# In layer 2 of a decoder kernel, the value product is put directly behind the scores, ahead of the projection of keys and values

## The chip, the cores and the metric

The kernel runs on one core of one Trainium2 chip. The metric is the device time of one execution in microseconds (us), as a median over several executions; smaller is better. TensorE (PE in the profile) does the matrix products, VectorE (DVE) and ScalarE (ACT) take results out of PSUM and do softmax and norms, GpSimd (POOL) does part of the elementwise work, and SyncE (SP) issues the transfers. The engines run side by side, each through its own list of instructions in order, and meet through semaphores.

## What is computed

One decoder block over 8 sequences of 128 tokens with 512 features, all in float32, in three layers with a layer norm behind each:

```python
x = _layernorm(x + attn(x, w_qkv, w_o))             # layer 1: causal self attention, 32 heads, 8 KV heads of 128
x = _layernorm(x + xattn(x, ctx, Wq, Wk, Wv, Wo))   # layer 2: cross attention, see below
x = _layernorm(x + ffn(x, ...))                     # layer 3: gated, quantised + low rank weights

def xattn(latents, context, Wq, Wk, Wv, Wo):
    kv = concatenate([context, latents], axis=1)    # 256 keys for each sequence
    q = rms_norm(latents @ Wq); k = rms_norm(kv @ Wk); v = kv @ Wv
    probs = softmax(q @ k.T / sqrt(128))            # 4 query heads share one KV head
    return (probs @ v) @ Wo
```

## The kernel before

**Precision.** Each float32 operand is split in a high part (rounded, names ending in H, written by ACT) and a low part (the rest, names ending in L, mostly by DVE), and each product is three matmuls: high by high, high by low, low by high.

**Tiling.** Each attention layer is a chain of 64 steps (`STEPS`): 8 head groups `g` (4 query heads and their KV head) by 8 sequences `b`, with `s = 8 g + b`. Groups 1 to 6 run in a hardware loop whose body is 8 steps; the first and the last group are written out. Every engine has a function `step(a, g, b)` (`a` is 0 for layer 1 and 1 for layer 2), which lists that engine's work of the step by hand. This order is what the change touches: no planner stands behind it.

**One step of layer 2 on PE**, in the order of the list:

- `scores(1, g, b)`: queries by keys for step `s`, 12 matmuls of 256 columns (L553). It waits for the split queries and keys, and for the exponentials of step `s - 1`, which read the same PSUM banks.
- `project_kv(1, g, b)`: keys and values for step `s + 3`, from context and latents, 24 matmuls of 256 columns (L519) into bank 7; it raises `kv_done`.
- `weigh_values(1, s - 2, b - 2)`: the value product of step `s - 2`, 6 matmuls of 512 columns (L579) into bank 4; it waits for the split probabilities (`dve_p`), two halves with three matmuls each, and for the values (`dve_v`) and the emptied bank (`dve_o`); it raises `pv_done`.
- `project_q_heads(g, b)`: queries of step `s + 3`, 12 matmuls of 512 columns (L479).
- `project_out(1, g, b)`: output projection of step `s - 2`, 12 matmuls of 512 columns (L594); it waits for the split outputs (`dve_o`) of that same step.

So the value product and the output projection of one step `s - 2` stand in the same step, and between them ACT takes the high part of the outputs (`high_outputs`, tile OH, L734) and DVE the low part (`low_outputs`, tile OL, L972).

**ACT in a step of layer 2**: split queries and keys of `s + 1` (QH, KHL), four exponentials (L837), `high_outputs` of `s - 2` (waits for `pv_done`), `high_new_values` of `s + 3` (waits for `kv_done`; writes the values, which the profile names QH because they lie in the second half of that tile, then kraw and two squares, L787 to L791), at `b == 4` the split of the next group's key and value weights (wkH), then the high parts of the probabilities of `s - 1` (PH), four squares of the queries (L861, which wait for DVE's turn of the queries), and at `b == 4` the split of the next group's query weights (wqH, four pieces).

**DVE in a step of layer 2**: maximum of the scores (L1114), nbias (L1119), low parts of queries and keys, reciprocal of the sums, OL, low part of the new values, at `b == 4` wkL, the turns of probabilities, queries and keys (L1069, L1078, L1082), the low parts of the probabilities of `s - 1` (PL, two pieces), the residual (L1034), and at `b == 4` two pieces of wqL; POOL does the other two. The probabilities themselves go out to DRAM and back in another layout (`send_p`, `fetch_p` on SP's queue) between the turn and PH.

The last three steps of layer 2 have no further keys, values or queries to project, and the value products of steps 61 to 63 stand elsewhere in the list.

Of the kernel before, what the change touches and what calls it, by code (L numbers as in the profile page):

```python
# [76 lines left out]
def need(eng, sem, count):  # L77

    if isinstance(count, int) and count <= 0:
        return  # L80
    eng.wait_ge(sem, count)


def peeled(g):

    return isinstance(g, int)


def live(g, b, shift):

    return not peeled(g) or 0 <= B * g + b + shift < STEPS


def build(nc, t):
    with ExitStack() as top:
# [174 lines left out]
        def by_pe(a, s):  # L270

            return a == 1 and isinstance(s, int) and BY_PE <= s < STEPS

        def by_dma(a, g, b, shift):

            return live(g, b, shift) and not (peeled(g) and by_pe(a, B * g + b + shift))
# [18 lines left out]
        def q_live(a, g, b):  # L295

            return live(g, b, 4)

        def v_slot(a, b):

            return b % (4 if a == 0 else B)
# [157 lines left out]
        def _(pe):  # L459
            def parts(lH, lL, rH, rL):  # L460
                return ((lH, rH), (lH, rL), (lL, rH))
# [37 lines left out]
            def project_kv(a, g, b):  # L499

                ahead = AHEAD[a]
                sn = B * g + b + ahead
                bb_ = (b + ahead) % B
                if bb_ == 0:
                    pe.wait_ge(dve_wkv, g + (b + ahead) // B + G * a + 1)
                need(pe, dve_v[a], sn)
                if a == 0 and peeled(g) and sn == 0:
                    pe.wait_ge(dve_x, NC)
                if a == 1 and peeled(g) and sn == 0:
                    pe.wait_ge(pool_c, 2 * NC)  # L510
                    pe.wait_ge(dve_v[0], STEPS)
                tiles = ((xH, xL),) if a == 0 else ((cH, cL), (xH, xL))
                for j, (sH, sL) in enumerate(tiles):
                    if a == 1 and peeled(g) and sn < B and j == 1:
                        pe.wait_ge(dve_lnt, sn + 1)
                    for c in range(NC):
                        tok = slice(bb_ * S, (bb_ + 1) * S)
                        for i, (l, r) in enumerate(parts(sH[:, c, tok], sL[:, c, tok], wkH[:, c, :], wkL[:, c, :])):
                            mm = pe.matmul(ps[:, B_P1, j * 2 * HD:(j + 1) * 2 * HD], l, r,  # L519
                                           start=c == 0 and i == 0, stop=c == NC - 1 and i == 2)  # L520
                mm.then_inc(kv_done[a], 1)
# [7 lines left out]
            def scores(a, g, b):  # L529
                s = B * g + b  # L530
                half, tok = (b // 4 if a == 0 else 0), slice((b % 4) * S, (b % 4 + 1) * S)
                if a == 1:
                    pe.wait_ge(dve_q[1], s + 1)
                elif b % 4 == 0:
                    pe.wait_ge(dve_q[0], s + 4)
                pe.wait_ge(dve_k[a], s + 1)
                need(pe, dve_add if a == 0 else act_exp[1], s)
                if a == 1 and peeled(g) and s == 0:
                    pe.wait_ge(dve_add, STEPS)
                n = S * (a + 1)  # L540
                for h in range(HPG):
                    out = ps[:, B_S + h // 2, h % 2 * 256:h % 2 * 256 + 256]
                    if a == 0:


                        pe.matmul(out, QH[:, half, h, tok], KHL[:, b % 2, :, 0:n], start=True, stop=False,
                                  skip_group_check=True)
                        mm = pe.matmul(out[:, 0:n], QL[:, half, h, tok], KHL[:, b % 2, 0, 0:n], start=False, stop=True,
                                       skip_group_check=True)
                    else:  # L550
                        for i, (l, r) in enumerate(parts(QH[:, half, h, tok], QL[:, half, h, tok],
                                                         KHL[:, b % 2, 0], KHL[:, b % 2, 1])):
                            mm = pe.matmul(out, l, r, start=i == 0, stop=i == 2)  # L553
                mm.then_inc(sc_done[a], 1)

            def turn_probs(s):

                pe.wait_ge(pool_p[1], s + 1)
                if s == BY_PE:
                    pe.wait_ge(act_q[1], STEPS)  # L560
                    pe.wait_ge(dve_lnt, B)
                else:
                    pe.wait_ge(dve_p[1], 2 * s)
                for j in range(2):
                    for h in range(HPG):
                        mm = pe.transpose(ps[:, B_T + j, h * S:(h + 1) * S], pr[:, h, j * S:(j + 1) * S], ident[:, :])
                mm.then_inc(pt_done, 1)

            def weigh_values(a, s, b):

                if a == 0 and isinstance(s, int) and s == 0:
                    pe.wait_ge(dve_q[0], 5)
                vH, vL = (v[:, v_slot(a, b)] for v in values[a])
                pe.wait_ge(dve_v[a], s + 1)
                need(pe, dve_o[a], s)
                for j in range(a + 1):
                    pe.wait_ge(dve_p[a], (a + 1) * s + j + 1)
                    for i, (l, r) in enumerate(parts(vH[:, j], vL[:, j], PH[j][:, :], PL[j][:, :])):
                        mm = pe.matmul(ps[:, B_O, :], l, r, start=j == 0 and i == 0, stop=j == a and i == 2)  # L579
                mm.then_inc(pv_done[a], 1)  # L580

            def project_out(a, g, b):
                s = B * g + b
                if a == 0 and peeled(g) and s == 2:
                    pe.wait_ge(dve_q[0], 6)
                par = b % 2
                pe.wait_ge(dve_o[a], s - 1)
                need(pe, dve_y[a], s - 2)
                for h in range(HPG):
                    if b == 2:  # L590
                        pe.wait_ge(dve_wo if h < 2 else pool_wo, 2 * (g + G * a) + h % 2 + 1)
                    tok = slice(h * S, (h + 1) * S)
                    for i, (l, r) in enumerate(parts(OH[:, par, tok], OL[:, par, tok], woH[:, h], woL[:, h])):
                        mm = pe.matmul(ps[:, B_Y, :], l, r, start=h == 0 and i == 0, stop=h == HPG - 1 and i == 2)  # L594
                mm.then_inc(o_done[a], 1)
# [33 lines left out]
            def step(a, g, b):  # L629
                s = B * g + b  # L630
                tail = a == 1 and peeled(g) and s >= STEPS
                if live(g, b, 0):
                    scores(a, g, b)
                if tail and live(g, b, -2):
                    project_out(a, g, b)
                if a == 1 and peeled(g) and BY_PE < s <= STEPS:
                    turn_probs(s - 1)
                if a == 1 and live(g, b, 3):
                    project_kv(1, g, b)
                if by_dma(a, g, b, -2):  # L640
                    weigh_values(a, s - 2, b - 2)
                if a == 1 and live(g, b, 3):
                    project_q_heads(g, b)
                early_kv = a == 0 and peeled(g) and s == -2
                if early_kv:
                    project_kv(0, g, b)
                if a == 0 and q_live(0, g, b):
                    project_q(g, b)
                if peeled(g) and s in NORM_TURN[a]:
                    turn_norm(NORM_TURN[a][s])  # L650
                if a == 0 and live(g, b, 1):
                    turn_keys(g, b)
                if a == 1 and peeled(g):
                    for c in FF_EARLY.get(s, ()):
                        turn_x2(c)
                if a == 0 and live(g, b, 2) and not early_kv:
                    project_kv(0, g, b)
                if live(g, b, -2) and not tail:
                    project_out(a, g, b)
                if a == 1 and peeled(g) and by_pe(1, s - 1):  # L660
                    weigh_values(1, s - 1, b - 1)
                if a == 1 and peeled(g):
                    for c in FF_LATE.get(s, ()):
                        turn_x2(c)

            pe.wait_ge(id_ok, 1)
            for i in range(WARM_UP):
                pe.transpose(ps[:, B_P1, i % 4 * P:(i % 4 + 1) * P], ident[:, :], ident[:, :])
            steps(pe, step, STEPS + 2)


# [780 lines left out]
```

## Time and profile before

| | us |
|---|---|
| median of 3 runs | 1489.47 |
| lowest and highest | 1485.85, 1489.65 |
| the profiled execution | 1488.66 |
| its span in the trace | 1486.8 |
| around the span (1488.66 - 1486.8) | 1.9 |

| engine | busy us | share of the span |
|---|---|---|
| PE | 1404.5 | 94% |
| DVE | 1070.2 | 72% |
| ACT | 846.8 | 57% |
| POOL | 571.2 | 38% |

Layer 1 lies at about 0 to 590 us of the span, layer 2 at about 590 to 1390 us and layer 3 behind it. Busy time counts a matmul from its start to its modelled end; since matmuls overlap in the pipeline, the distance from one start to the next is what a matmul costs in a stream. The trace gives for each instruction its start, its duration, and in brackets how long the engine stood idle before it and what released it. The granted clock is 1.00 at full speed (2.4 GHz) and 0.50 at the lower level (1.2 GHz).

### The profile page before, as it was taken

The page shows a single profiled execution, that of the slowest core. Times are in us where ns is not written, and L with a number is a line of the kernel's source. Part 1 is how long each engine was busy: PE and PEld are TensorE (multiplying, and loading weights), DVE is VectorE, ACT ScalarE, POOL GpSimd, SP SyncE. Part 2 cuts the span into 40 slices and gives each one's busy share as a digit, 9 for nine tenths or more (in the row PEclk, how much of TensorE's full clock was granted, in tenths as well). Part 3 has the DMA queues.
Part 4 walks back from the last instruction along what each step waited for, and adds up shares of the span by engine and source line. Part 5 has one row for each costly group of instructions (what it writes and reads, how often), then busy time and mean ns, then how long its engine had stood idle before and what let it go on. Part 6 is the DMA issues. An engine that isn't in the chain of part 4 may idle for free.

```text
span 1486.8 us, 25664 instructions
## 1 busy us (share of the span) xinstructions
PE 1404.5 (94%) x7746; PEld 1199.4 (81%) x7746; DVE 1070.2 (72%) x1887; ACT 846.8 (57%) x2881; POOL 571.2 (38%) x898
## 2 busy tenths in 40 slices
PE   8999999999999997889999999999999999996898
PEld 6888888888888885778888888888888888884666
DVE  5767777777777777567677776777767777785877
ACT  4544555454545454466676666666667676664552
POOL 1313232323323244344354444544444444442454
PEclk9999999999999999999999999999999999998999
DMA  6233323333333343365766757667566675654001
GB/s 233 79 114 85 115 80 118 85 106 85 106 92 102 90 133 99 104 191 138 209 182 180 205 157 215 178 193 202 161 202 187 194 206 158 177 163 153 22 1 57
DMA packets 156424, 206.42 MB, mean 139 GB/s; under 512 B 17627, under 2 KB 114395, under 8 KB 154163
## 3 DMA queue, kind: packets, MB, share of 16 engines
q1 hardware_dynamic: 156339, 205.51, 46.8%
q8 instruction: 26, 0.43, 0.1%
q14 instruction: 59, 0.48, 0.1%
HBM read 129.42 MB, written 76.02 MB: 138 GB/s over the span
## 4 chain that ended last, share of the span: by engine, by line
PE 44%; issue 26%; DVE 12%; POOL 9%; ACT 5%; DMA 2%; SPq 1%; POOLq 0%; DVEq 0%; ACTq 0%
PE ps L594 12%; PE ps L519 10%; PE ps L479 9%; POOL pr L1314 6%; PE ps L579 5%; PE ps L553 5%; ACT pr L837 2%; PE ps L699 2%; POOL pr L1312 2%; DVE nmax L1114 1%; POOL wqL L1291 1%; DVE wqL L972 1%; POOL woL L1291 1%; DVE OL L972 1%; DMA rawq<-in_wq 1%
## 5 line engine op out<-in xcount | busy, mean ns | idle before, releaser
L1312 POOL TENSOR_TENSOR pr<-pr,rsum 128x128 f32<-128x128 f32 (+1 forms) x128 | 69.2, 541 | 699.5 <-DVE rsum L1040 699.5
L594 PE MATMUL ps<-woH,OH 128*128 128x512 f32 x512 | 209.3, 409 | 47.8 <-DVE OL L972 41.9
L837 ACT ACTIVATE pr<-ps,nbias,qsc 128x256 f32<-128x256 f32 x256 | 141.2, 562 | 121.1 <-DVE nbias L1119 120.5
L734 ACT ACTIVATE OH<-ps 128x512 fp32r<-128x512 f32 x128 | 76.8, 600 | 226.9 <-PE ps L579 225.9
L594 PE MATMUL ps<-woL,OH 128*128 128x512 f32 x512 | 205.7, 402 | 0.0
L594 PE MATMUL ps<-woH,OL 128*128 128x512 f32 x512 | 204.5, 399 | 0.0
L1314 POOL TENSOR_SCALAR pr<-pr,rsum 128x128 f32<-128x128 f32 (+1 forms) x384 | 182.5, 491 | 0.0
L594 PEld LDWEIGHTS ps<-woH,OH 128*128 128x128 f32 x512 | 99.2, 194 | 77.1 <-DVE OL L972 48.1
L1069 DVE STREAM_TRANSPOSE pT<-pr 128x512 f32<-128x512 f32 (+1 forms) x125 | 121.1, 969 | 55.8 <-POOL pr L1314 54.7
L519 PE MATMUL ps<-wkH,xH 128*128 128x256 f32 x512 | 150.0, 293 | 4.0 <-DVE wkL L972 2.6
L972 DVE TENSOR_TENSOR PL<-PT,PH 128x512 fp32r<-128x512 f32 x186 | 122.9, 687 | 33.7 <-ACT PH L734 33.7
L519 PE MATMUL ps<-wkH,xL 128*128 128x256 f32 x512 | 144.6, 282 | 0.0
L519 PE MATMUL ps<-wkL,xH 128*128 128x256 f32 x512 | 144.6, 282 | 0.0
L833 ACT ACTIVATE pr<-sc_b,nmax 128x128 f32<-128x128 f32 x256 | 99.7, 392 | 65.3 <-DVE nmax L1111 65.3
L734 ACT ACTIVATE PH<-PT 128x512 fp32r<-128x512 f32 x186 | 112.3, 650 | 22.4 <-DMA PT<-turned_p 21.3
L861 ACT ACTIVATE ps<-ps 128x128 f32<-128x128 f32 x256 | 67.8, 265 | 97.5 <-DVE qkT L1078 97.5
L1040 DVE RECIPROCAL rsum<-sums 128x4 f32<-128x4 f32 x128 | 22.7, 177 | 135.3 <-ACT pr L837 82.1
L972 DVE TENSOR_TENSOR OL<-ps,OH 128x512 fp32r<-128x512 f32 x128 | 87.9, 686 | 44.3 <-ACT OH L734 44.3
L594 PEld LDWEIGHTS ps<-woH,OL 128*128 128x128 f32 x512 | 99.6, 194 | 22.1
L594 PEld LDWEIGHTS ps<-woL,OH 128*128 128x128 f32 x512 | 99.6, 195 | 17.8
L1034 DVE TENSOR_TENSOR acc<-ps,acc 128x512 f32<-128x512 f32 x128 | 87.9, 687 | 28.7 <-PE ps L594 26.1
L519 PEld LDWEIGHTS ps<-wkH,xH 128*128 128x128 f32 x512 | 97.6, 191 | 11.7 <-DVE wkL L972 5.1
(170 smaller groups left out, 4185.1 us busy)
## 6 DMA issues: line engine op xcount, KB each, us to landing
turned_p<-pT SPq DMA_DIRECT2D x244, 128.0 KB, 2.3
PT<-turned_p SPq DMA_DIRECT2D x61, 512.0 KB, 3.6
turned_qk<-qkT SPq DMA_DIRECT2D x256, 96.0 KB, 2.0
QKt<-turned_qk SPq DMA_DIRECT2D x64, 384.0 KB, 3.5
rawq<-in_wq SPq DMA_DIRECT2D x64, 256.0 KB, 3.4
rawko<-in_wo SPq DMA_DIRECT2D x16, 1024.0 KB, 6.9
turned_p<-pT SPq DMA_DIRECT2D x256, 64.0 KB, 1.8
PT<-turned_p SPq DMA_DIRECT2D x64, 256.0 KB, 2.7
```

The source lines that it names most:

```text
L479: mm = pe.matmul(ps[:, B_P0, :], l, r, start=c == 0 and i == 0, stop=c == NC - 1 and i == 2)
L519: mm = pe.matmul(ps[:, B_P1, j * 2 * HD:(j + 1) * 2 * HD], l, r, start=c == 0 and i == 0, stop=c == NC - 1 and i == 2)
L553: mm = pe.matmul(out, l, r, start=i == 0, stop=i == 2)
L594: mm = pe.matmul(ps[:, B_Y, :], l, r, start=h == 0 and i == 0, stop=h == HPG - 1 and i == 2)
L734: return act.activation(out, src, ACT.Copy, scale=scale)
L833: x = act.activation(pr[:, h, 0:S], sc_b[:, h * S:(h + 1) * S], ACT.Exp, bias=nmax[:, h:h + 1], accum_out=sums[:, h:h + 1])
L837: x = act.activation(pr[:, h, :].rearrange("p (j k r) -> p k j r", j=2, k=4), keys, ACT.Exp, bias=nbias[:, h:h + 1], scale=qsc[:, b % 2, h ...
L972: return dve.tensor_tensor(out, src, f32(hi), ALU.subtract)
L1034: dve.tensor_tensor(acc[:, bb_, :], ps[:, B_Y, :], acc[:, bb_, :], ALU.add).then_inc(dve_y[a], 1)
L1069: dve.transpose(pT[:, 0:HPG * n].rearrange("p (k m c) -> p k m c", k=4, c=32), (pr[:, :, 0:S].rearrange("p h (k r) -> p k h r", r=32) if a ...
L1312: pool.tensor_tensor(pr[:, 0, 0:n], pr[:, 0, 0:n], rsum[:, 0:1].to_broadcast([P, n]), ALU.mult)
L1314: x = pool.tensor_scalar(pr[:, h, 0:n], pr[:, h, 0:n], rsum[:, h:h + 1], 1.0, ALU.mult, ALU.mult)
```

## The change

In PE's list of a step, the two lines that issue the value product of step `s - 2` go in front of the two lines that issue the projection of keys and values of step `s + 3`. Layer 1 keeps its order, because there the projection of keys and values stands further down in the list. No other engine's list, no wait and no buffer is changed.

```diff
                     project_out(a, g, b)
                 if a == 1 and peeled(g) and BY_PE < s <= STEPS:
                     turn_probs(s - 1)
+                if by_dma(a, g, b, -2):
+                    weigh_values(a, s - 2, b - 2)
                 if a == 1 and live(g, b, 3):
                     project_kv(1, g, b)
-                if by_dma(a, g, b, -2):
-                    weigh_values(a, s - 2, b - 2)
                 if a == 1 and live(g, b, 3):
                     project_q_heads(g, b)
```

## Rows read from the trace of the kernel before

**Rows 1.** Windows: stretch, each engine's busy us, granted clock, DMA share, GB/s.
```profile
690.00:1300.00 610.00, 596.97 (x3473) 525.25 (x3472) 443.31 (x771) 408.99 (x1480) 277.23 (x450) 0.99 0.65 187
```

**Rows 2.** Waits, 690 to 1300 us: us in total, times, longest.
```profile
PE ps L594 <- DVE OL L972: 13.0, 7, 1.9
```

**Rows 3.** Timeline of an ordinary step: start us, duration us, engine, line, idle before.
```profile
900.48 0.28 PE L553 MATMUL ps<-KHL,QL 128*128 128x256 f32 x1
...
900.80 1.23 DVE L1114 TENSOR_REDUCE nmax<-ps 128x4 f32<-128x1024 f32 x1 [0.74 <-PE ps L553]
...
904.63 0.39 PE L579 MATMUL ps<-PH,QL 128*128 128x512 f32 x1
...
905.06 0.60 ACT L734 ACTIVATE OH<-ps 128x512 fp32r<-128x512 f32 x1 [0.50 <-PE ps L579]
...
905.55 0.38 ACT L734 ACTIVATE QH<-ps 128x256 fp32r<-128x256 f32 x1
...
909.18 1.25 DVE L972 TENSOR_TENSOR PL<-PT,PH 128x512 fp32r<-128x512 f32 x2
```

**Rows 4.** Timeline, PE, the next ordinary step: first matmul of each part.
```profile
910.35 0.40 PE L553 MATMUL ps<-KHL,QH 128*128 128x256 f32 x2
...
911.78 0.28 PE L519 MATMUL ps<-wkH,cH 128*128 128x256 f32 x1
...
914.66 0.40 PE L579 MATMUL ps<-PH,QH 128*128 128x512 f32 x1
...
916.05 0.39 PE L479 MATMUL ps<-wqH,xH 128*128 128x512 f32 x1
```

**Rows 5.** Timeline, steps b = 4 and 5 of one group: ACT and DVE.
```profile
868.43 0.20 ACT L837 ACTIVATION_READ_ACCUMULATOR pr<-ps,nbias,qsc 128x1 f32 x1
...
869.15 0.60 ACT L734 ACTIVATE OH<-ps 128x512 fp32r<-128x512 f32 x1 [0.51 <-PE ps L579]
...
869.64 0.38 ACT L734 ACTIVATE QH<-ps 128x256 fp32r<-128x256 f32 x1
...
874.81 0.26 ACT L861 ACTIVATE ps<-ps 128x128 f32<-128x128 f32 x1 [2.01 <-DVE qkT L1078]
...
875.02 1.25 DVE L972 TENSOR_TENSOR PL<-PT,PH 128x512 fp32r<-128x512 f32 x2
...
877.62 2.56 DVE L972 TENSOR_TENSOR wqL<-rawq,wqH 128x512 fp32r<-128x512 f32 x2 [0.74 <-ACT wqH L734]
```

**Rows 6.** Timeline, all engines, step b = 5 and the start of step b = 6.
```profile
883.73 0.60 ACT L734 ACTIVATE OH<-ps 128x512 fp32r<-128x512 f32 x1
...
888.25 1.25 DVE L972 TENSOR_TENSOR PL<-PT,PH 128x512 fp32r<-128x512 f32 x2
```

**Rows 7.** Chain that ended last: output projections behind three stalls (start us, us).
```profile
659.66 5.49 PE ps L594 x12
...
791.65 4.60 PE ps L594 x12
...
885.10 3.04 PE ps L594 x12
```

**Rows 8.** Windows behind four stalls; the column ahead of the last two is the clock.
```profile
699.80:703.00 3.20, 3.20 (x11) 2.62 (x10) 3.20 (x6) 1.82 (x10) 1.99 (x3) 0.50 0.47 116
885.10:888.50 3.40, 3.40 (x17) 2.88 (x18) 2.77 (x5) 1.80 (x9) 3.24 (x7) 1.00 0.07 17
658.80:665.40 6.60, 5.74 (x15) 4.63 (x16) 4.68 (x8) 4.32 (x19) 4.32 (x8) 0.50 0.90 292
602.60:606.00 3.40, 3.37 (x17) 2.88 (x18) 0.55 (x1) 0.00 (x0) 0.00 (x1) 1.00 0.33 80
```

**Rows 9.** Timeline, PE: the stall at 602.63, and two in the entry to layer 2.
```profile
602.63 0.50 PE L594 MATMUL ps<-woH,OH 128*128 128x512 f32 x1 [1.61 <-DVE OL L972]
...
651.04 0.47 PE L579 MATMUL ps<-PH,QH 128*128 128x512 f32 x1 [0.48 <-DVE PL L972]
...
659.66 0.80 PE L594 MATMUL ps<-woH,OH 128*128 128x512 f32 x1 [4.23 <-DVE OL L972]
```

## The prediction

> **What bounds the kernel now.** I read the windows first. From 690 to 1300 us, nearly all of layer 2, PE is busy in 596.97 of 610.00 us, DVE in 443.31, ACT in 408.99 and POOL in 277.23 [rows 1]. So PE sets the pace here, and putting its work in another order can bring back only what PE loses to waits or to a low clock, 13.03 us of idle time in this stretch. The view of waits says where the idle time is: one entry holds 13.0 us, the first matmul of the output projection waiting for OL, 7 times, up to 1.9 us [rows 2]. It is once in each of the seven groups that refill their weights, always at b = 5. In every other step PE goes from part to part without a gap: scores 911.78 - 910.35 = 1.43 us, keys and values 914.66 - 911.78 = 2.88, value product 916.05 - 914.66 = 1.39 [rows 4]. ACT does wait for the value product in such a step, 0.50 us [rows 3], but nobody waits for ACT there; that idle time is free, and removing it brings nothing by itself.
>
> **The change, part by part.**
>
> *The matmuls.* None is added or removed: 6 of the value product and 24 of the projection change places in 59 steps (s = 2 to 60 of layer 2). In layer 1 the moved lines are already in the wanted order, and in steps 61 to 63 there is nothing to project. The order of columns (256 behind 512 and so on) occurs at other seams already and leaves no gap there, as 12 scores of 256 behind the 512 wide output projection take 1.43 [rows 4]. I price the new seams at zero. The nearest row bounds them at the difference of one wide and one narrow matmul start, 1.39/6 - 2.88/24 = 0.11 us in 59 steps, 6.5 us either way, but I take zero since both kinds of seam run at the plain pace, and keep only 0.02 of it (1.2 us) for the range.
>
> *The value product comes 2.88 us earlier.* It now needs PL of its step 2.88 us earlier. In an ordinary step the two pieces of PL run from 909.18, 1.25 us, to 910.43 [rows 3]; the value product will want the first at 911.78 and the second three matmuls (0.69) later, at 912.47 [rows 4]: 2.0 us in hand. Behind a group's stall it is less. At b = 6, PL ends at 889.50 [rows 6] and the second piece is wanted at 885.10 + 3.04 + 1.43 + 0.69 = 890.26 [rows 4, 7]: 0.8 us. At b = 5 it is least: PL runs 875.02 to 876.27 [rows 5], and going back from the output projection at 885.10 by the stall of 1.86 and the three parts (2.77, 1.39, 2.88, the first of them 12 wide matmuls at 1.39/6), scores end at 876.2, or up to 0.3 before it, as the idle time is counted from the modelled end of a matmul. The second piece is wanted at 876.6 to 876.9, so some 0.3 us are in hand, and 0.5 more by what follows. Behind a wait there would stand the projection of keys and values and that of the queries, but their step's output projection stands 1.86 us anyway, so a short wait there costs nothing. I price the wait at zero.
>
> *The projection of keys and values comes 1.39 us later*, and so does `kv_done`, on which ACT's new values wait. What ends on time? A 256 wide matmul releases its reader 900.80 - 900.48 = 0.32 us behind its start, a 512 wide one 905.06 - 904.63 = 0.43 us [rows 3]. The last matmul of the projection will start 0.12 us before the queries do, at 915.93, and release ACT at 916.25. Today the last one of the value product starts at 915.82 and releases OH at the same 916.25, and the new values follow 905.55 - 905.06 = 0.49 us behind OH [rows 3]. So the new values are taken 0.49 us earlier than now, although their matmuls end later, and OH no longer waits for PE, but follows directly on the last exponential. Every later instruction of ACT's list in that step can move up by 0.49. The projection of the queries and the output projection keep their places on PE. No transfer is moved; SP, POOL and DVE keep their lists, and a probability tile is asked for no earlier than PL is.
>
> *What that does at b = 4 and 5.* Follow the stall back from OL at the output projection of b = 5 [rows 5, 6]: OH at 883.73 directly behind the exponentials, these behind nbias and the maximum, this behind wqL on DVE (877.62, which stood 0.74 for wqH), wqH on ACT behind the squares of the queries, these (874.81, stood 2.01) for the turn of the queries on DVE, the turns behind wkL, which takes the low part of wkH, and wkH in ACT's list behind the new values (869.64), these behind OH at 869.15, which stood 0.51 us for the value product. Every link waits for the one before, so the chain starts on PE. With the change OH can start right behind the last exponential (its sum is read from 868.43), at about 868.53, and the new values at 869.15 instead of 869.64: 0.49 us gained, carried through the chain. The output projection of b = 5 stands 1.86 - 0.49 = 1.37 us. Seven stalls: 7 x 0.49 = 3.4 us. Bounds: 0 if something unseen in the chain is as late (7 x 0), and 869.15 - 868.53 = 0.62 us each if `kv_done` turned out not to hold it, 4.3 us.
>
> *The clock behind these stalls.* Behind three of the seven stalls the granted clock is 0.50, that is 1.2 GHz [rows 8] (one of them, at 699.8, is shown; the others are at 791.9 and 1252.7), behind the other four it is 1.00 [rows 8] (885.1 is shown). PE had worked without a gap until each stall. The price stands in the chain: 4.60 us for the twelve matmuls against 3.04 [rows 7], 1.56 us. All three: 4.7 us. Would a stall of 1.37 us still be followed by the low level? The longest one that is clearly shorter, 1.61 us at 602.63, is not [rows 8, 9], and I find none shorter in the trace that is. So I take all 4.7 us as gained, with 0 as the other end.
>
> The Trainium skill, TensorE: Matmul & The Clock Gate, section "A second HAM failure mode: psum-queue depth-cycling", says that short pauses between groups of matmuls, if they come often, are enough to swing the clock between its two levels. By it the seven pauses, as many as now and still above a microsecond, would go on costing their 4.7 us. The trace agrees that short pauses can do it (three of seven at 1.86 us), and does not show it for shorter ones.
>
> *The entry into layer 2.* At s = 2 the value product waits for PL until 651.04 [rows 9]; today the projection of keys and values runs ahead of it in that time, afterwards it stands behind it and PE is idle some 3.4 us longer. That pushes keys, values and queries by 2.88 us. But the output projection of that step stands 4.23 us for OL, which hangs on wo's split, the maximum and the exponentials, not on PE [rows 9]; 4.23 - 2.88 = 1.35 us of cover remain. So this wait costs nothing. The low clock that today lies from 658.8 to 665.4 [rows 8] costs 5.49 - 3.04 = 2.45 us [rows 7], all of it uncovered. The longest pause will now be the earlier one, ahead of 651.04, so the same loss should fall on work that has 1.35 us to spare: 1.35 us gained. Bounds 0 and 2.45.
>
> *Sum.* 1488.66 - 3.4 - 4.7 - 1.35 = 1479.2 us for an execution like the profiled one. The median of the three runs is 1489.47, 0.8 us above the profiled one; so 1480.0.
>
> **Rivals.**
>
> *The low clock stays* (by the page above, or because it does not care for half a microsecond). Then only the stalls shrink, and perhaps the entry: 1489.5 - 3.4 - 0 to 1.35, that is 1484.7 to 1486.1. For it: the low level follows only three of seven equal stalls, so chance has a part in it, and the lowest run of before (1485.85) is 3.6 us below the median. Against it: no low clock behind any shorter stall.
>
> *The chain does not move.* The 0.5 us of ACT vanish at the next wait, for instance because the turn of the queries or a weight piece is late by itself. Nothing is gained at the stalls, and the clock behind them stays: 1488 to 1489.5. Against it: each bracket in rows 5 names the link before.
>
> *Slower: the value product waits behind the scores.* If PL comes later than the scores end, PE stands, and with it the 24 matmuls of keys and values and the 12 of the queries, and nothing hides that in a step without a stall. It decides from the point where PL is over 2.0 us later than in rows 3 in ordinary steps, or 0.8 us at b = 6. If PL were 2.2 us late throughout (a slow return of the probabilities from DRAM), some 50 steps would lose 0.2 us each, 10 us, against 3.4 gained: 1496. Against it: PL's start follows DVE's own list, not a transfer, and that list moves earlier.
>
> *It does not do what it says* is excluded for layer 2; only the exit is untouched.
>
> **How the numbers follow.** Forecast (stalls shorter, low clock gone behind most) 0.62, 1480.0, its own spread 1477 to 1483. Low clock stays 0.23, 1484.7 to 1486.1. Chain does not move 0.11, 1489. Slower 0.04, 1496. The range reaches from 1476 (4.3 at the stalls, 4.7 behind them, 2.45 at the entry and 1.2 from the seams, 12.7 in all, off 1489.5) to 1486.5, which takes in the first rival; about 0.18 is left out. A difference of 0.3%, 4.5 us, is about what a measurement of this kernel can tell from no change, so faster means below 1485.0: the forecast and a third of the first rival, 0.70. Within: the rest of it and the second, 0.26. Slower 0.04.
>
> **What would show it.** In the new profile OH in an ordinary step has no bracket with L579, and the new values' piece stands at most 0.1 us for L519. The wait of the output projection for OL is still there 7 times, at 1.3 to 1.4 us, with 1.00 as the clock behind it. The projections keep 2.88 us and the value product 1.39, with no wait for PL but at s = 2, where it grows to some 3.5 us, while the 4.23 us falls to about 1.3. The prediction is wrong if a wait of L579 for PL appears in the loop, or if the stalls keep 1.86 us, or if the clock behind stalls of 1.4 us is 0.50 as often as before.

## The result and the profile after

The changed kernel takes 1479.53 us as the median of five runs (1475.71 to 1481.34), the kernel before 1488.65 beside it (1485.85 to 1489.65). The ratio is 0.9937 with a 95% interval of 0.9918 to 0.9956: 0.4 to 0.8% faster. A second measurement of the same kernel, further below, gave 0.9928 [0.9914, 0.9942]. The forecast was 1480.0.

The profiled execution took 1479.53 us, with a span of 1477.6. The row of the windows that answers to [rows 1], and the two entries of the waits that answer to [rows 2] (the first of them for PE's weight loads):

```profile
690.00:1300.00 610.00, 598.81 (x3536) 530.46 (x3535) 452.44 (x783) 414.51 (x1504) 276.69 (x452) 1.00 0.65 190
```
```profile
PEld ps L594 <- DVE OL L972: 14.1, 7, 2.0
...
PE ps L594 <- DVE OL L972: 11.2, 7, 1.6
```

The same stretch holds 598.81 us of PE's work instead of 596.97 and more matmuls (3536 instead of 3473). The wait for OL is still there seven times, but 1.6 us long and not 1.9. One more wait of the kernel before is gone. It is one of PE's weight loads, ahead of the queries at b = 5, and neither [rows 2] nor the prediction has it:

```profile
PEld ps L479 <- DVE wqL L972: 2.6, 7, 0.4
```

An ordinary step, as in [rows 3] and [rows 4] (timeline; start, duration, engine, line, what the engine waited for):

```profile
896.29 0.40 PE L579 MATMUL ps<-PH,QH 128*128 128x512 f32 x1
...
897.68 0.28 PE L519 MATMUL ps<-wkH,cH 128*128 128x256 f32 x1
...
897.96 0.56 ACT L837 ACTIVATE pr<-ps,nbias,qsc 128x256 f32<-128x256 f32 x1 [2.14 <-DVE nbias L1119]
...
900.13 0.60 ACT L734 ACTIVATE OH<-ps 128x512 fp32r<-128x512 f32 x1
...
900.42 0.28 PE L519 MATMUL ps<-wkH,xL 128*128 128x256 f32 x1
...
900.74 0.39 ACT L734 ACTIVATE QH<-ps 128x256 fp32r<-128x256 f32 x1
```

OH has no bracket any more; it follows on the exponentials. The new values (named QH) start 900.74 - 900.42 = 0.32 us behind the start of the last matmul of keys and values, the release time that the prediction took from the scores, and 0.61 us behind OH instead of 0.49: here `kv_done` is what holds them, as worked out.

Steps b = 4 and 5 of a group, as in [rows 5] and [rows 6]:

```profile
870.57 0.26 ACT L861 ACTIVATE ps<-ps 128x128 f32<-128x128 f32 x1 [2.00 <-DVE qkT L1078]
...
870.79 1.25 DVE L972 TENSOR_TENSOR PL<-PT,PH 128x512 fp32r<-128x512 f32 x2
...
872.11 0.40 PE L579 MATMUL ps<-PH,QH 128*128 128x512 f32 x1
...
873.38 2.55 DVE L972 TENSOR_TENSOR wqL<-rawq,wqH 128x512 fp32r<-128x512 f32 x2 [0.74 <-ACT wqH L734]
...
877.30 0.56 ACT L837 ACTIVATE pr<-ps,nbias,qsc 128x256 f32<-128x256 f32 x1 [2.50 <-DVE nbias L1119]
...
879.48 0.60 ACT L734 ACTIVATE OH<-ps 128x512 fp32r<-128x512 f32 x1
...
880.11 0.69 DVE L972 TENSOR_TENSOR OL<-ps,OH 128x512 fp32r<-128x512 f32 x1 [0.31 <-ACT OH L734]
...
880.86 0.50 PE L594 MATMUL ps<-woH,OH 128*128 128x512 f32 x1 [1.59 <-DVE OL L972]
```

The links of the chain carry the same brackets as before (2.00 for the turn, 0.74 for wqH, 0.31 for OH): nothing in it got faster, all of it moved. The value product at 872.11 finds PL in time, and its second half too.

How far it moved is best read from fixed points on PE, the first score of b = 4 and the output projection of b = 5. Before, one group has them at 1047.00 and 1068.85, 21.85 us apart:

```profile
1047.00 0.40 PE L553 MATMUL ps<-KHL,QH 128*128 128x256 f32 x2
...
1068.85 0.50 PE L594 MATMUL ps<-woH,OH 128*128 128x512 f32 x1 [1.86 <-DVE OL L972]
```

and after it is 972.02 - 950.67 = 21.35:

```profile
950.67 0.40 PE L553 MATMUL ps<-KHL,QH 128*128 128x256 f32 x2
...
972.02 0.50 PE L594 MATMUL ps<-woH,OH 128*128 128x512 f32 x1 [1.61 <-DVE OL L972]
```

So 0.50 us per group is gained, though the bracket fell only from 1.86 to 1.6: for the other 0.24 PE itself arrives earlier at the place where it waits. Some 0.08 of that are the two steps of 11.15 us instead of 11.19 (below). The rest is what PE lost to the wait for wqL shown above: before, the value product of b = 5 and the queries behind it take 1.48 and 4.87 us up to the next part, of which 1.86 are the bracket, after 1.39 and 4.51. The idle time in a bracket and the gain are not the same thing.

The clock behind the stalls, as in [rows 7] and [rows 8]. In the chain the twelve matmuls take 3.02 us behind each of the seven stalls (no 4.6 is left), and the windows read 1.00:

```profile
698.61 3.03 PE ps L594 x12
...
789.75 3.02 PE ps L594 x12
...
880.86 3.02 PE ps L594 x12
```
```profile
789.80:793.20 3.40, 3.40 (x18) 2.90 (x19) 2.83 (x5) 1.80 (x8) 3.24 (x7) 1.00 0.08 19
```

The entry, as in [rows 9], with the first output projection of layer 2 at 663.41, which has no bracket now, and the window that shows the low clock:

```profile
653.85 0.77 PE L579 MATMUL ps<-PH,QH 128*128 128x512 f32 x1 [3.39 <-DVE PL L972]
...
656.54 0.41 PE L519 MATMUL ps<-wkH,cH 128*128 128x256 f32 x1
...
663.41 0.39 PE L594 MATMUL ps<-woH,OH 128*128 128x512 f32 x1
```
```profile
652.60:659.40 6.80, 5.55 (x20) 5.01 (x21) 6.51 (x11) 5.21 (x17) 3.59 (x3) 0.50 0.73 210
```

The wait for PL has grown from 0.48 to 3.39 us, and the one of 4.23 us for OL is gone.

**Where the 9.2 us of the two spans are** (1486.8 - 1477.6), by marks on PE in both traces. From the scores of step 2 to those of step 3 of layer 2: 18.96 us before, 17.34 after, 1.6 less. From there to the first stall: 33.31 and 32.48, 0.8 less. From the first to the seventh stall: 698.25 to 1252.59 is 554.34, 698.61 to 1245.42 is 546.81, 7.5 less. From there to the output projection that stands in step 61 of the list: 90.93 and 89.14, 1.8 less. Behind it 0.2 less. Against this stand 2.8 us more ahead of the moved lines: the scores of step 2 start at 648.79 instead of 645.98, because this execution has the low clock in two more places there, one of which is this window:

```profile
628.70:632.10 3.40, 3.40 (x12) 2.74 (x11) 0.42 (x1) 0.00 (x0) 0.00 (x0) 0.50 0.21 67
```

Nothing of the program differs up to that point.

A group without low clock takes 91.87 us before and 91.13 after, 0.74 less. The chain gives 0.50 of it. The other 0.24 lie in the ordinary steps, 11.15 us instead of 11.19: the 24 matmuls of keys and values take 2.86 us instead of 2.88, the 12 of the queries 2.75 instead of 2.77.

### The profile page after: what moved, and what is told of

Read it like the earlier page. It is cut to its first block, busy times and chain, and to the rows that moved or that the text cites. A ratio compares the mean times of both kernels' runs of the same rounds, so it can differ in the third digit from the quotient of the medians.

```text
span 1477.6 us, 25664 instructions
## 1 busy us (share of the span) xinstructions
PE 1400.2 (95%) x7746; PEld 1199.1 (81%) x7746; DVE 1072.2 (73%) x1887; ACT 844.1 (57%) x2881; POOL 565.5 (38%) x898
## 4 chain that ended last, share of the span: by engine, by line
PE 45%; issue 26%; DVE 11%; POOL 9%; ACT 5%; DMA 3%; SPq 1%; POOLq 0%; DVEq 0%; ACTq 0%
PE ps L594 11%; PE ps L519 10%; PE ps L479 9%; POOL pr L1314 6%; PE ps L579 5%; PE ps L553 5%; PE ps L699 2%; ACT pr L837 2%; POOL pr L1312 1%; DVE nmax L1114 1%; POOL wqL L1291 1%; DVE wqL L972 1%; POOL woL L1291 1%; DMA rawq<-in_wq 1%; DVE OL L972 1%
```

## The experiments

All times are medians, all ratios are against the kernel before in the same series, with 95% intervals.

### Only at b = 4, and everywhere but there

The edit is shown against the changed kernel; the comment stands only here:

```diff
                 if a == 1 and peeled(g) and BY_PE < s <= STEPS:
                     turn_probs(s - 1)
-                if by_dma(a, g, b, -2):
+                early_pv = a == 1 and b == 4        # the other kernel: b != 4
+                if early_pv and by_dma(a, g, b, -2):
                     weigh_values(a, s - 2, b - 2)
                 if a == 1 and live(g, b, 3):
                     project_kv(1, g, b)
+                if not early_pv and by_dma(a, g, b, -2):
+                    weigh_values(a, s - 2, b - 2)
```

> The value product goes in front of the keys and values only in the steps with b = 4 of layer 2; elsewhere the old order. Theory (the chain of weight splits starts on PE at b = 4): the output projection of b = 5 starts 0.47 us earlier after the queries than in the kernel before, as in the changed kernel, one group takes 91.4 us instead of 91.87, the granted clock behind these stalls is 1.00, and the run is 7 x 0.47 + 4.7 = 8 us faster than before, near 1480.6. An ordinary step keeps 11.19 us. Rival (the order helps in every step): only an eighth of the gain, 1487 to 1488.

> The value product goes in front everywhere in layer 2 except at b = 4. Theory: the stall at b = 5 stays at 1.86 us, with the clock at 0.50 behind some of the seven; what is left is what the new seams give, 0.04 us a step as in the changed kernel (11.15 instead of 11.19), 2 us in all, and 1.6 us at the entry: 1485, of which 3.6 us gained. Rival (the order helps in every step): nearly all of the gain, 1480 to 1481.

Only at b = 4: 1480.22 us, 0.9958 [0.9946, 0.9971], that is 6.2 us less than before by the ratio, where 8 were expected. Everywhere but there: 1485.85, 0.9996 [0.9983, 1.001]. In the chain of the first, the seven output projections behind the stalls take 3.02 us each. Three of them:

```profile
698.68 3.02 PE ps L594 x12
...
790.02 3.02 PE ps L594 x12
...
881.35 3.02 PE ps L594 x12
```

The same view of the second kernel:

```profile
697.57 4.60 PE ps L594 x12
...
790.81 3.02 PE ps L594 x12
...
882.47 4.62 PE ps L594 x12
```

The distances of the starts are the length of a group: 91.33 us in the first (before 91.87), 91.66 without and 93.24 with low clock in the second. The stalls are 1.55 and 1.81 to 1.86 us. One step in eight carries the gain, because the chain behind the stall starts there. The change in the other seven steps gives 0.2 us a group, and with three of seven stalls again followed by low clock the median does not show it: the expected 3.6 us are at most 2.5 by the interval. In the first kernel both paces stand side by side: its step b = 4 takes 2.86 and 2.75 us for keys, values and queries, its other steps 2.88 and 2.77. So the 0.04 us belong to the order within the step.

### The same head start without touching PE

In ScalarE's list, with PE's old order:

```diff
-                if a == 1 and by_dma(1, g, b, -2):
+                if a == 1 and b != 4 and by_dma(1, g, b, -2):
                     high_outputs(1, s - 2, b - 2)
                 if a == 1 and live(g, b, 3):
                     high_new_values(1, s + 3, b + 3)
+                if a == 1 and b == 4 and by_dma(1, g, b, -2):
+                    high_outputs(1, s - 2, b - 2)
```

> PE's order of the kernel before; in ScalarE's list the high part of the outputs goes behind the new values, at b = 4 of layer 2 alone. Theory: it takes the wait for the value product out of the head of the chain without touching PE, so the stall at b = 5 shrinks by about 0.5 us, to 1.4, a group takes 91.4 us, the clock behind it is 1.00 and the run lies near 1480.6; an ordinary step stays at 11.19. Rival (PE's own order is what counts): no change, 1488.6.

1480.57 us, 0.9956 [0.9943, 0.9969], as expected near 1480.6, though 6.5 us less than before by the ratio and not 8. The entry of the waits that was 13.0 us in [rows 2] reads:

```profile
PE ps L594 <- DVE OL L974: 9.9, 7, 1.4
```

A group takes 91.25 us, and no stall is followed by low clock. The gain in a group is 91.87 - 91.25 = 0.62 us, just the bound that the prediction gave for the case that `kv_done` does not hold the new values. With PE's old order it doesn't. That ScalarE stood for the value product at the head of the chain is therefore the cause of the lost half microsecond, and the new place of the value product is one way of two to be rid of it.

### Putting the half microsecond back

The changed kernel with three, then seven short copies at b = 4, ahead of the split of the key and value weights (the lines that allocate `spare` are left out here, and the comment stands only here):

```diff
                 if a == 1 and b == 4 and refill:
+                    for i in range(3):                 # or 7
+                        act.activation(spare[:, i], ident[:, 0:64], ACT.Copy)
                     split_wkv(w + 1)
```

> The changed kernel with three short copies on ScalarE (64 columns each, into a tile that nobody reads) ahead of the split of the key and value weights at b = 4: about 0.3 us, which puts the stall at b = 5 back near the 1.86 us of before. Theory (the clock falls behind stalls of 1.8 us and not behind 1.6): one to four of seven stalls are followed by 0.50 again; 7 x 0.3 + 1.6 to 6.2 us more than the changed kernel, 1483 to 1488. Rival (the missing low clock was chance or came from the order): 1479.5 + 2.1 = 1481.6 with no low clock behind the stalls.

> As the run with three short copies, but with seven: about 0.75 us instead of 0.3 ahead of the weight split, so the stall at b = 5 grows to about 2.3 us. Theory (the longer the stall, the more often the clock falls behind it): four to seven stalls are followed by 0.50, none of them was at 1.6 us and three at 1.85; 1479.5 + 7 x 0.75 + 6 to 11 = 1491 to 1496. Rival (about three of seven whatever the length): 1479.5 + 5.2 + 4.7 = 1489.4.

Three copies: 1486.09 us, 0.9996 [0.9987, 1.0005]. The stall is 1.85 us, and three of seven are followed by 0.50 (the first two and the fifth; 0.51 is the second's window, cut a little wide):

```profile
701.10:704.50 3.40, 3.40 (x10) 2.65 (x9) 3.26 (x6) 1.81 (x11) 2.28 (x3) 0.50 0.41 97
793.20:796.60 3.40, 3.40 (x9) 2.62 (x10) 2.96 (x5) 1.80 (x9) 3.24 (x6) 0.51 0.12 27
886.20:889.60 3.40, 3.40 (x17) 2.89 (x18) 2.81 (x5) 1.80 (x9) 3.24 (x7) 1.00 0.08 20
```

A group without low clock takes 91.58 us, 0.45 more than the changed kernel. So three copies undo the gain: 7 x 0.45 = 3.2 us of stall and 4.7 of clock in the profiled execution. The medians of the two series are 6.6 us apart; by the ratios, 0.9996 against 0.9937, it is 8.8.

Seven copies: 1486.97 us, 0.9993 [0.9979, 1.0007]; expected were 1491 to 1496, and 1489.4 by the rival. Neither came true. The copies cost 1.13 us a group (92.26), more than the 0.75 expected, but the stall at the output projection did not grow past 1.86. What grew is a wait at another place:

```profile
PE ps L595 <- DVE OL L975: 12.9, 7, 1.9
...
PE ps L580 <- DVE PL L975: 2.5, 7, 0.4
...
PEld ps L480 <- DVE wqL L975: 1.1, 6, 0.2
```

(The line numbers are shifted in this kernel.) It is the value product of b = 5, 0.35 us each time: 1.13 us of delay less the 0.8 us that the prediction had in hand there (0.3, and 0.5 from the earlier chain). The last row says why the stall stays at 1.86 us. The weights of the queries wait for wqL, and behind wqL VectorE takes the maximum, from which the exponentials, OH and OL follow. Once PE waits for wqL itself, a later wqL moves the queries and OL by the same time, and the bracket between them cannot grow. The kernel before has the same wait, which is why its stalls read 1.86 us too. So "the longer, the more often" was not tested by this run: no stall of it is longer than in the kernel before. Only one of the seven pairs of waits is followed by low clock. With both runs the count is 10 of 28 behind stalls of 1.81 to 1.89 us in the four kernels that have them (3, 3, 3 and 1 of seven), and none of 28 behind stalls of 1.42 to 1.65 us in four others (the changed one, b = 4 alone, ScalarE's swap, and one below). The seven stalls of one execution stand at a fixed distance, so they are not seven independent draws, and each kernel has one trace. The executions without a trace point the same way. Their granted clock, as a mean over a whole execution, is 0.984 for the kernel before (23 runs of this series), 0.983 with three copies (12) and 0.982 everywhere but at b = 4 (11), against 0.987 at b = 4 alone (5) and 0.989 with ScalarE's swap (5); seven copies have 0.986 (12).

### Once more the changed kernel

> The changed kernel once more, beside the kernel before. Theory (no low clock behind stalls of 1.6 us): none of seven stalls is followed by 0.50, a group takes 91.1 us in all of layer 2, and the ratio is again 0.992 to 0.996. Rival (their absence in the first profile was chance): two to four of seven are. The low stretches between 590 and 660 us, ahead of the moved lines, fall as they like: scores of step 2 start anywhere from 646 to 649 us.

1477.96 us, 0.9928 [0.9914, 0.9942]. The chain, first and last of the seven:

```profile
698.20 3.04 PE ps L594 x12
...
1245.32 3.06 PE ps L594 x12
```

None of the seven stalls of 1.60 us is followed by low clock, which makes it none of 35. The mean granted clock is 0.988 over these six executions, 0.984 over the eleven of the kernel before beside them. A group takes 91.15 to 91.20. The scores of step 2 start at 649.19 here, at 646.93 in another kernel below with the same program up to there: a difference of over 2 us that comes with the execution and not with the change. The entry differs as well: from the scores of step 2 to those of step 3 it is 16.53 us here, 17.34 in the first profile and 18.96 before, as here only one half of the low stretch at the entry is left.

### What the stall itself is worth: two ways at it

On the changed kernel, ScalarE splits the query weights ahead of the squares:

```diff
+                if a == 1 and b == 4 and refill:
+                    act.wait_ge(q_done[1], s + 4)
+                    for m in WQ_ORDER:
+                        split_wq(w + 1, m)
                 if a == 1 and live(g, b, 3):
                     act.wait_ge(dve_tq, s + 4)
...
-                if a == 1 and b == 4 and refill:
-                    act.wait_ge(q_done[1], s + 4)
-                    for m in WQ_ORDER:
-                        split_wq(w + 1, m)
```

> The changed kernel; in ScalarE's list at b = 4 the split of the query weights goes ahead of the squares of the queries, into the 2.0 us for which ScalarE waits for VectorE there. Theory (the stall at b = 5 hangs on the chain of weight splits): VectorE no longer waits 0.74 us for the high parts, the stall of 1.60 falls by at least that, to 0.9 or less, 1472 to 1474.5. Rival (another part of the chain is as late, for instance VectorE slowed by GpSimd's earlier low parts): 1477 to 1480.

1474.64 us, 0.992 [0.9903, 0.9937], just above the 1472 to 1474.5 expected. The wait for OL is gone from the list of PE's waits, and this is what stands in its place (timeline of VectorE, then of GpSimd, then of PE):

```profile
868.69 2.94 DVE L972 TENSOR_TENSOR PL<-PT,PH 128x512 fp32r<-128x512 f32 x2
...
868.10 2.98 POOL L1291 TENSOR_TENSOR wqL<-rawq,wqH 128x512 fp32r<-128x512 f32 x2
...
871.69 0.50 PE L579 MATMUL ps<-PH,QH 128*128 128x512 f32 x1 [0.73 <-DVE PL L972]
```

PL's two pieces take 2.94 us instead of 1.25, at the same time as GpSimd's two pieces of wqL. The value product behind the scores waits 0.73 us for them. This is the slower rival of the prediction, met in another kernel.

On the changed kernel, VectorE takes the maximum of b = 5 first:

```diff
                         dve.tensor_tensor(nbias[:, :], nmax[:, :], qsc[:, b % 2, :], ALU.mult).then_inc(dve_max[1], 1)
+                if a == 1 and b == 5 and refill:
+                    for m in (0, 1):
+                        split_wq(w + 1, m, WQ_ORDER.index(m))
...
-                if a == 1 and b == 4 and refill:
-                    for m in (0, 1):
-                        split_wq(w + 1, m, WQ_ORDER.index(m))
```

> The changed kernel; in VectorE's list the two low parts of the query weights go from the end of step b = 4 behind the maximum and nbias of step b = 5. Theory: the exponentials, OH and OL of b = 5 come 2.5 us earlier, the output projection waits no more, and the wait moves to the projection of the queries at b = 5, which needs the low parts, at about 0.3 us: 1.3 us less in each of seven groups, 1470 to 1472. Rival (the wait only changes its name): queries wait 1.2 us or more and the time stays at 1477 to 1480.

1463.54 us, 0.9843 [0.9826, 0.986], the fastest kernel of this study. PE has no idle time at all from 690 to 1300 us:

```profile
690.00:1300.00 610.00, 610.00 (x3609) 542.64 (x3608) 460.69 (x805) 423.04 (x1539) 280.60 (x467) 1.00 0.66 192
```

It lies 6.5 us below the range expected. A group takes 8 x 11.15 = 89.2 us, 1.93 less than in the changed kernel and not 1.3 less, which makes 4.4 of it: the wait of the queries, expected at 0.3 us, did not come. The two pieces of wqL take half of what they took behind the residual (2.55 us in the changed kernel, above), because GpSimd is then through with its own, from 865.90 to 868.45. What runs beside GpSimd now is nbias, which takes 1.15 us instead of 0.16. The timeline of GpSimd and VectorE at b = 5:

```profile
865.90 2.55 POOL L1291 TENSOR_TENSOR wqL<-rawq,wqH 128x512 fp32r<-128x512 f32 x2 [2.16 <-ACT wqH L734]
...
867.33 1.15 DVE L1119 TENSOR_TENSOR nbias<-nmax,qsc 128x4 f32<-128x4 f32 x1
868.40 1.28 DVE L972 TENSOR_TENSOR wqL<-rawq,wqH 128x512 fp32r<-128x512 f32 x2
```

The Trainium skill, GPSIMD Engine Reference, section "1. Specifications", says that GpSimd's interfaces to SBUF are shared with VectorE and that they contend when a VectorE instruction has two inputs in SBUF. The rows agree: PL and wqL, with two such inputs each, take twice their time or more beside GpSimd's wqL.

Both edits together:

> The two edits together. Theory: neither the queries nor the output projection wait at b = 5; all of the 1.60 us in seven groups is gained, 11 us, 1468 to 1470, a group takes 8 x 11.15 = 89.2 to 89.5 us. Rival (the edits reach the same microsecond): no more than the better of the two.

1471.33 us, 0.9899 [0.988, 0.9919], with 1468 to 1470 expected: worse than the second edit alone, as the wait for PL of 0.7 us comes back with the early split. (By the starts on PE it costs 1.1 us a group: the value product's six matmuls at b = 5 take 2.48 us instead of 1.39.)

```profile
PE ps L579 <- DVE PL L972: 4.4, 6, 0.7
```

### The two edits with the old order of PE

> VectorE's maximum ahead of the low parts of the query weights, but PE's order of the kernel before. Theory (the moved value product gains by the stall at b = 5; without that stall only the seams, 0.04 us a step, and the entry are left of it): a group takes 89.5 us instead of 89.2, 7 x 0.3 + 1.4 us more than with the new order, 1466 to 1468. Rival (the new order is worth its 9 us anyway): 1472.

> ScalarE's early split of the query weights, but PE's order of the kernel before. With the new order PE stood 0.73 us at b = 5 for the low parts of the probabilities, which took VectorE 2.94 us instead of 1.25 while GpSimd worked on the query weights. Theory (that wait is the price of the value product standing directly behind the scores): in the old order it is covered by the 24 matmuls of keys and values, no wait of L579 for PL at b = 5, a group takes 90.3 to 90.6 us instead of 90.75, and the run lies at 1472 to 1475, not slower than with the new order. Rival (the new order helps here as well): 1477 or more.

Maximum first, old order: 1472.29 us, 0.9903 [0.9887, 0.992]. That is 8.8 us more than with the new order, where 2.5 to 4.5 were expected; the rival, which said 1472, came true. The traces give 6.4 of them between the scores of step 2 and the output projection in step 61 (1327.03 - 648.96 = 678.07 us, with the new order 1318.58 - 646.93 = 671.65): 1.6 at the entry (from the scores of step 2 to those of step 3, 18.14 against 16.50) and 0.7 in each group. Each group has, beside its eight steps of 11.19, 0.3 to 0.4 us at b = 5, where the queries wait for wqL:

```profile
PEld ps L479 <- DVE wqL L972: 4.0, 7, 0.6
```

I had left that out, though the kernel before shows a smaller one (2.6 us in all, above). It is the same half microsecond: in the old order the whole list of ScalarE and VectorE at b = 4 is that much later, and where OL no longer feels it, wqL does. The remaining 2 us lie ahead of the moved lines (the scores of step 2 start at 648.96, with the new order at 646.93).

Early split, old order: 1482.59 us, 0.9967 [0.9954, 0.9979]; expected were 1472 to 1475, so this theory of mine fell and its rival, 1477 or more, held. There is no wait for PL, as foretold, but the output projection stands for OL again:

```profile
PE ps L594 <- DVE OL L972: 11.5, 7, 1.6
```

A group takes 91.50 us, with the new order 90.75. The wait of 0.73 us for PL appears only with the new order, but it is no net price of it. PL and OL hang on one chain on VectorE (PL, residual, wqL, maximum, then exponentials and OL), and PE has to stand for it at one place or the other; with the new order it stands earlier and less.

Twice in the thirteen traces the clock falls with no wait of 1.8 us or more near it, both times ahead of the moved lines. One is at 8.4 us in the trace of the early split with the new order, behind waits of 0.50 and 1.06 us. The other is in this trace, in front of layer 2 (timeline of PE, the chain, and a window):

```profile
602.95 0.63 PE L602 MATMUL ps<-ident,acc 128*128 128x128 f32 x4 [1.36 <-DVE xL L972]
...
605.19 0.79 PE L594 MATMUL ps<-woH,OH 128*128 128x512 f32 x1 [1.61 <-DVE OL L972]
```
```profile
605.19 5.49 PE ps L594 x12
```
```profile
604.20:607.60 3.40, 2.41 (x6) 1.93 (x7) 1.45 (x4) 0.00 (x0) 0.55 (x1) 0.50 0.43 107
```

The clock falls at 604.2 us, before the second wait is over, and the twelve matmuls take 5.49 us. Ten of the thirteen traces have this pair of waits, and only here does the clock fall at it. So "no low clock behind 1.6 us" holds for the stalls at b = 5, each of which PE reaches after work almost without a gap, and is no general bound.

## Why the prediction was right

**What bounds the kernel.** PE sets the pace and only its waits and its clock can be won: confirmed. The kernel without any wait in this stretch has PE busy in 610.00 of 610.00 us and gains 7 x (91.13 - 89.2) = 13.5 us over the changed one there. The medians of the two series are 16.0 us apart, by the ratios it is 14.0. One thing was overlooked in the waits: beside PE's 13.0 us for OL, its weight loads waited 2.6 us for wqL.

**The chain, 3.4 us.** Right in mechanism and size: 0.50 us per group by the marks on PE, 7 x 0.50 = 3.5. It was shown from three sides: b = 4 alone has the gain, the rest of the steps do not, and ScalarE's swap gives it without PE. The limit by `kv_done` (0.49 and not 0.62) is seen in the row at 900.74. The forecast of the bracket itself, 1.37 us, was too low; it reads 1.60, as PE arrives 0.24 us earlier and is counted as waiting sooner. Most of that is the overlooked wait for wqL, which ended with the change; it is also why 1.86 us was as long as this stall could get.

**The clock, 4.7 us.** Right in this execution: three low stretches of 1.56 us each are gone. None of 35 stalls of 1.42 to 1.65 us was followed by low clock and 10 of 28 of 1.81 to 1.89 were. The reading of the Trainium skill (TensorE: Matmul & The Clock Gate, section "A second HAM failure mode: psum-queue depth-cycling") by which seven short pauses would go on costing the same did not come true at 1.6 us; with pauses of 1.85 us it describes what is seen. That the length of the stall decides is supported by the counts and by the mean clocks, and not proven: all kernels in question have one trace each, and the clock that fell at two waits of 1.36 and 1.61 us in front of layer 2 shows that the length of a single wait is not all that counts. What was never shown is where between 1.65 and 1.81 the behaviour changes, why seven copies gave one and not three, and what a stall longer than 1.9 us would do, as none was made.

**The entry, 1.35 us.** 1.6 by the marks. The low clock did move to the earlier pause, where it cost 1.30 us on the value product (2.69 instead of 1.39) and 1.24 on the keys and values (4.12 instead of 2.88). These 2.5 us were more than the cover of 1.35, so the wait for OL vanished entirely instead of shrinking to 1.3. In the second execution the entry gained 2.4 us (18.96 - 16.53), near the bound of 2.45: how much comes back here depends on where the low clock falls.

**The seams, 0.** Mis-sized: 0.04 us a step less, some 2.1 us over layer 2, outside the 0.02 kept for the range. Both paces were seen in one kernel, so it is real; its cause stays open.

**What the sum owes to luck.** The terms that can be traced add to 3.5 + 4.7 + 1.6 + 2.1 = 11.9 us; the profiled execution then gave 2.8 back to low clock ahead of the change. The median came within 0.5 us of 1480.0 with the seams and this loss nearly cancelling. The second measurement, 1477.96, is as fair a value. And the lower end of the range was put at 1476 where its own terms, 12.7 off 1489.5, give 1476.8; nothing hangs on that.

**The rivals.** Low clock stays: not at 1.6 us. The chain doesn't move: no. Slower by a wait for PL: not here, but the place and the margin at b = 5 were right. With 1.13 us of delay the wait of 0.35 us appeared at b = 5, just where 0.8 us were said to be in hand.

## What to carry to other kernels

An engine that is nearly always busy can still gain from a new order of its own list, if the order shortens the chain that ends in its one wait; follow that wait back, link by link, until a link waits for the busy engine itself. Only the step in which that chain starts pays (here one in eight; the others gave 0.04 us each), and the same gain may be had on the other side of the link, from ScalarE's list. Look at the waits of the weight loads too, not only at those of the matmuls: a short one there showed that the next link was nearly as late. Then ask what else could break the chain: putting the maximum in front of a weight split that nobody needs yet was by itself worth 1.0% (0.9903), the change 0.6 to 0.7%, and both together 1.6%.

## What was not expected of the hardware

The matmuls of one and the same part ran 0.5 to 1% faster in the new order (2.86 against 2.88 us for 24, 2.75 against 2.77 for 12), in every step and without any wait. And a stall of 1.85 us on TensorE cost more than its length: 10 times of 28 the granted clock behind it was 0.50, for another 1.56 us, while none of the 35 stalls that were 0.2 to 0.4 us shorter had that. Elsewhere the clock fell at two waits of 1.36 and 1.61 us close together, in one of ten traces that have them.
